# First feed-forward layer: roots as powers on GpSimd, later zeroing, and projection weights loaded later in two parts

## The edit

GpSimd computes the roots of the first layer as powers with exponent -0.5, one instruction for each half; the small VectorE instructions go. GpSimd's zeroing of `hb1` is split: the first half of the experts stays ahead of the roots, the second half stands behind the null biases of attention; the slope constants move ahead of it. The load of `w_all` is cut in two: the first part is issued once TensorE has done `first(1)`, the second once it has done the first step of `second`, ahead of the other attention loads. ScalarE's first rounding of these weights moves behind the relu of block 2, and the second waits for the second part. Filler products change from 4 wide and 10 narrow to 3 and 2 ahead of the roots, from 2 to 3 behind the first root, and from 4 to 2 behind `first(1)`.

```diff
--- before.py
+++ after.py
@@ -47,24 +47,6 @@
-def rsqrt_step(nc, k, out, v, tmp, tmp2):
...
@@ -206,6 +185,8 @@
             @block.sync
             def _(sp):
                 opening["sync"](sp)
+                sp.wait_ge(h_full, 2)
+                opening["sync_between"](sp)
                 sp.wait_ge(r_full, 1)
                 opening["sync_later"](sp)
 
@@ -223,7 +204,12 @@
                 nc.gpsimd.tensor_tensor(rstd[:, :], var[:, :], powers[:, :], ALU.pow).then_inc(rstd_ready, 1)
             if opening:
                 opening["gpsimd"](pool)
-                pool.wait_ge(rstd_ready, PARTS)
+                nc.gpsimd.memset(powers[:, :], -0.5).then_inc(powers_made, 1)
+                pool.wait_ge(powers_made, 1)
+                for q in range(PARTS):
+                    pool.wait_ge(var_ready, q + 1)
+                    nc.gpsimd.tensor_tensor(rstd[:, part(q)], var[:, part(q)], powers[:, part(q)], ALU.pow).then_inc(rstd_ready, 1)
+                pool.wait_ge(z_ready[1], 2)
                 opening["gpsimd_later"](pool)
 
         @block.tensor
@@ -231,8 +217,8 @@
             if opening:
                 opening["tensor"](pe)
             if opening:
-                keep_clock_wide(nc, ident, ps[7][:, :], 4)
-            keep_clock(nc, ident, ps[7][:, 0:P], 10 if opening else 4)
+                keep_clock_wide(nc, ident, ps[7][:, :], 3)
+            keep_clock(nc, ident, ps[7][:, 0:P], 2 if opening else 4)
             if measured:
                 pe.wait_ge(var_ready, 1)
                 keep_clock(nc, ident, ps[7][:, 0:P], 3)
@@ -240,7 +226,7 @@
                 keep_clock(nc, ident, ps[7][:, 0:P], 1)
             else:
                 pe.wait_ge(rstd_ready, 1)
-                keep_clock(nc, ident, ps[7][:, 0:P], 2)
+                keep_clock(nc, ident, ps[7][:, 0:P], 3)
 
             for q in range(PARTS):
                 pe.wait_ge(z_ready[q], 1 if measured else 2)
@@ -316,7 +302,7 @@
                 pe.wait_ge(g_by[by], PER)
             first(0)
             first(1)
-            keep_clock(nc, ident, ps[7][:, 0:P], 4 if opening else 2)
+            keep_clock(nc, ident, ps[7][:, 0:P], 2)
             second_of(0)
             first(2)
             second_of(1)
@@ -436,7 +422,7 @@
             for g in (0, 2):
                 keep_tokens("act", act, 1, g)
             if zeroed:
-                act.wait_ge(zeroed, 1)
+                act.wait_ge(zeroed, 2)
             for j in range(INNER_STEPS):
 
                 act.wait_ge(raw_ready, j + 1)
@@ -445,7 +431,7 @@
                     rows = slice(F * s, F * s + F)
                     ins = nc.scalar.activation(hb[rows, mine, s, :], raw[rows, mine, :], ACT.Relu)
                 ins.then_inc(h_by["act"], 1)
-                if opening and j == 1:
+                if opening and j == 2:
                     opening["scalar_between"](act)
             if opening:
                 opening["scalar_later"](act)
@@ -474,16 +460,11 @@
             def variance(q):
 
                 dve.wait_ge(chain[q], 1).then_inc(chain[q], -1)
-                nc.vector.tensor_scalar(var[:, part(q)], mv[:, part(q), 1], EPS, None, ALU.add).then_inc(chain[q], 1)
+                nc.vector.tensor_scalar(var[:, part(q)], mv[:, part(q), 1], EPS, None, ALU.add).then_inc(var_ready, 1)
                 if q:
 
                     dve.wait_ge(z_centred, q)
                 nc.vector.tensor_scalar(nm[:, :], mv[:, part(q), 0], -1.0, None, ALU.mult).then_inc(nm_ready, 1)
-
-            def root(q, k):
-
-                dve.wait_ge(chain[q], 1).then_inc(chain[q], -1)
-                rsqrt_step(nc, k, rstd[:, part(q)], var[:, part(q)], tmp[:, part(q)], tmp2[:, part(q)]).then_inc(rstd_ready if k == 7 else chain[q], 1)
 
             def normalised(q, first, count):
 
@@ -508,30 +489,13 @@
                 measure(0, 0, SIZE)
                 aggregate_part(0)
                 variance(0)
-                root(0, 0)
-                root(0, 1)
-                root(0, 2)
                 opening["tokens"](dve, 1)
-                measure(1, 0, 2)
-                root(0, 3)
-                measure(1, 2, 2)
-                root(0, 4)
+                measure(1, 0, SIZE)
                 aggregate_part(1)
-                root(0, 5)
-                variance(1)
-                root(0, 6)
-                root(1, 0)
-                root(0, 7)
-                root(1, 1)
                 dve.wait_ge(rstd_ready, 1)
                 normalised(0, 0, 1)
-                root(1, 2)
+                variance(1)
                 normalised(0, 1, 1)
-                root(1, 3)
-                root(1, 4)
-                root(1, 5)
-                root(1, 6)
-                root(1, 7)
                 dve.wait_ge(rstd_ready, 2)
                 normalised(1, 0, 2)
             by_group = lambda a, q: a[:, columns(q)].rearrange("p (n t) -> p n t", t=GROUP)
@@ -554,7 +518,7 @@
             if loaded:
                 dve.wait_ge(loaded[1], 2 * 16)
             if zeroed:
-                dve.wait_ge(zeroed, 1)
+                dve.wait_ge(zeroed, 2)
             done = 0
             for j in range(INNER_STEPS):
 
@@ -1430,9 +1395,12 @@
             sp.dma_start(nk[:, :, :], d["null_kv"].rearrange("h c d -> (h c) d").unsqueeze(1).to_broadcast([ROWS, 2, DH])).then_inc(small_loaded, 16)
             for to, name, loaded in ((w1, "W1", first_loaded), (b1, "b1", first_loaded), (w2, "W2", second_loaded), (b2, "b2", second_loaded)):
                 sp.dma_start(to[:], d[name]).then_inc(loaded, 16)
-            sp.dma_start(w_all[:, :, :, :], d["w_qkv"]).then_inc(qkv_loaded, 16)
+
+        def load_weights(sp):
+            sp.dma_start(w_all[:, 0:HALF, :, :], d["w_qkv"][:, 0:HALF, :, :]).then_inc(qkv_loaded, 16)
 
         def load_later(sp):
+            sp.dma_start(w_all[:, HALF:, :, :], d["w_qkv"][:, HALF:, :, :]).then_inc(qkv_later_loaded, 16)
             sp.dma_start(wo[:, :, :], d["w_out"]).then_inc(attention_loaded, 16)
             sp.dma_start(wqT[:, :, :], d["w_qT"]).then_inc(attention_loaded, 16)
             sp.dma_start(dist[:, :], d["dist"]).then_inc(attention_loaded, 16)
@@ -1442,25 +1410,25 @@
         def make_constants(pool):
 
             nc.gpsimd.iota(tie_i[:, :], [[0, 4 * P // GROUP], [1, GROUP]], base=0, channel_multiplier=0).then_inc(iota_done, 1)
-            nc.gpsimd.memset(ident[:, :], 0.0).then_inc(ident_zero, 1)
-            pool.wait_ge(ident_zero, 1)
+            nc.gpsimd.memset(ident[:, :], 0.0).then_inc(filled, 1)
+            pool.wait_ge(filled, 1)
             nc.gpsimd.affine_select(out=ident[:, :], in_=ident[:, :], compare_op=ALU.not_equal, fill=1.0, base=0, pattern=[[-1, P]], channel_multiplier=1).then_inc(ident_made, 1)
-            nc.gpsimd.memset(hb1[:, :, :, :], 0.0).then_inc(hb_zeroed, 1)
-
-        def make_attention_constants(pool):
             for h, m in enumerate(slopes):
                 nc.gpsimd.memset(slope_neg[:, h:h + 1], float(-m))
                 ins = nc.gpsimd.memset(slope_inv[:, h // 2, h % 2:h % 2 + 1], float(1.0 / m))
             ins.then_inc(slopes_made, 1)
-
-            nc.gpsimd.memset(blk[:, :], 1.0).then_inc(blk_step, 1)
-            pool.wait_ge(blk_step, 1)
-            nc.gpsimd.affine_select(out=blk[:, :], in_=blk[:, :], compare_op=ALU.is_ge, fill=0.0, base=0, pattern=[[-32, 4]], channel_multiplier=1).then_inc(blk_step, 1)
-            pool.wait_ge(blk_step, 2)
+            nc.gpsimd.memset(hb1[:, 0:NE // 2, :, :], 0.0).then_inc(hb_zeroed, 1)
+
+        def make_attention_constants(pool):
+            nc.gpsimd.memset(blk[:, :], 1.0).then_inc(filled, 1)
+            pool.wait_ge(filled, 2)
+            nc.gpsimd.affine_select(out=blk[:, :], in_=blk[:, :], compare_op=ALU.is_ge, fill=0.0, base=0, pattern=[[-32, 4]], channel_multiplier=1).then_inc(filled, 1)
+            pool.wait_ge(filled, 3)
             nc.gpsimd.affine_select(out=blk[:, :], in_=blk[:, :], compare_op=ALU.is_ge, fill=0.0, base=31, pattern=[[32, 4]], channel_multiplier=-1)
             pool.wait_ge(small_loaded, 3 * 16)
             for h, m in enumerate(slopes):
                 nc.gpsimd.tensor_scalar(null_bias[:, h // 2, :, h % 2, :], null_dist[:, :, :], float(m), None, ALU.mult)
+            nc.gpsimd.memset(hb1[:, NE // 2:, :, :], 0.0).then_inc(hb_zeroed, 1)
 
 
             pool.wait_ge(null_squared, 1)
@@ -1469,7 +1437,7 @@
             pool.wait_ge(null_step, 1)
             nc.gpsimd.tensor_tensor(nkn[:, :, :], nkn[:, :, :], row_scales[0:ROWS, :].unsqueeze(1).to_broadcast([ROWS, 2, DH]), ALU.mult).then_inc(null_step, 1)
             pool.wait_ge(null_step, 2)
-            for n, pairs in enumerate((slice(0, 4), slice(4, HP + 1))):
+            for n, pairs in enumerate((slice(0, HALF), slice(HALF, HP + 1))):
                 pool.wait_ge(qkv_high, n + 1)
                 nc.gpsimd.tensor_tensor(wl[:, pairs, :, :], w_all[:, pairs, :, :], wh[:, pairs, :, :].bitcast(F32), ALU.subtract)
```

(16 more changed lines are left out.)

## What the kernel has to compute

```python
x = x + 0.5 * ffn(layernorm(x), Wc, bc, W1, b1, W2, b2)
x = x + attention(layernorm(x), gamma, w_q, w_kv, null_kv, q_scale, k_scale, w_out)
x = x + 0.5 * ffn(layernorm(x), Wc, bc, W1, b1, W2, b2)

def layernorm(x, eps=1e-5):
    return (x - mean(x)) / sqrt(var(x) + eps)

def ffn(x, Wc, bc, W1, b1, W2, b2):
    grouped = x.reshape(b, s // 32, 32, d)
    logits = einsum('bntd,des->bntes', grouped, Wc) + bc + tie      # 32 experts x 4 sets
    perm = logits == max(logits, over the 32 tokens t)
    permuted = einsum('bntd,bntes->bnesd', grouped, perm)
    inner = relu(einsum('bnesd,esdf->bnesf', permuted, W1) + b1)
    result = einsum('bnesf,esdf->bnesd', inner, W2) + b2
    return einsum('bnesd,bntes->bntd', result, perm)
```

## Baseline

| | |
|---|---|
| median of 3 runs | 252.35 us (252.16 to 253.36) |
| the profiled execution's own time | 253.91 us |
| its span on the slowest core (7) | 251.9 us |
| spans of cores 0 to 7 | 250.0, 247.3, 249.7, 250.0, 247.9, 248.8, 249.1, 251.9 us |
| mean granted clock of cores 0 to 7 | 0.993, 0.993, 0.984, 0.986, 0.993, 0.986, 0.984, 0.979 |
| busy: PE, DVE, ACT, POOL | 232.9, 188.2, 157.9, 99.8 us |
| w_all: issued, landed | 6.31 us, 21.5 us later |
| b2, the last of the layer's weights: issued, landed | 5.11 us, 17.6 us later |

### Its profile

One profiled execution on the slowest core, in us unless ns is written; L12 is line 12 of the kernel. 1 busy time (PEld: TensorE's weight loads), 2 busy tenths in 40 slices (PEclk: granted clock), 3 DMA queues, 4 the chain that ended last, 5 costly groups with the idle time before them and its releaser, 6 DMA issues. The chain is left out here.

```text
span 251.9 us, 7389 instructions; the slowest of 8 cores (247.3 to 251.9 us)
## 1 busy us (share of the span) xinstructions
PE 232.9 (92%) x2795; PEld 203.9 (81%) x2795; DVE 188.2 (75%) x525; ACT 157.9 (63%) x409; POOL 99.8 (40%) x263
## 2 busy tenths in 40 slices
PE   6885999899769999999999999999999999978995
PEld 2564997899647979999988989988979889757893
DVE  3784466757699699988879799788989798445443
ACT  2434483366729959948949948948948678322321
POOL 7172629100849565662338148469055001010000
PEclk9999799979999999999999999999999999997999
DMA  7999170000000000000000000000000000000001
GB/s 152 255 307 337 33 246 3 3 1 0 0 4 0 0 4 3 1 4 0 3 3 0 3 0 5 1 3 3 0 3 1 3 0 3 3 1 0 5 3 42
DMA packets 3218, 9.03 MB, mean 36 GB/s; under 512 B 496, under 2 KB 2416, under 8 KB 2800
## 3 DMA queue, kind: packets, MB, share of 16 engines
q1 hardware_dynamic: 3184, 8.58, 11.4%
HBM read 8.31 MB, written 0.26 MB: 34 GB/s over the span
## 5 line engine op out<-in xcount | busy, mean ns | idle before, releaser
L1112 ACT ACTIVATE a_prob<-a_prob,a_neg_max 128x1024 f32<-128x1024 f32 (+3 forms) x64 | 53.2, 836 | 25.9 <-DVE a_neg_max L1232 25.8
L1232 DVE CUSTOM_DVE_ANT_0 a_prob<-a_ring,dist,a_null_min 128x512 f32<-128x512 f32 (+1 forms) x64 | 44.7, 740 | 7.5 <-PE a_ring L970 7.0
L978 PE MATMUL a_ring<-ident,a_prob 128*128 128x128 f32 x320 | 42.9, 275 | 0.0
L996 PE MATMUL a_outT<-a_probT,a_v 128*64 128x128 f32 x640 | 38.9, 275 | 0.0
L996 PEld LDWEIGHTS a_outT<-a_probT,a_v 128*64 128x64 f32 x640 | 34.6, 137 | 4.2 <-issue 3.2
L978 PEld LDWEIGHTS a_ring<-ident,a_prob 128*128 128x128 f32 x320 | 35.5, 140 | 2.9 <-issue 1.7
L1105 ACT COPY a_probT<-a_ring 128x512 f32<-128x512 f32 (+1 forms) x56 | 27.6, 557 | 4.0 <-PE a_ring L978 3.9
L861 POOL TENSOR_TENSOR a_unit<-a_vectors,a_rnorm 128x512 f32<-128x512 f32 x22 | 22.5, 1043 | 17.0 <-DVEq L1285 15.9
L885 POOL TENSOR_TENSOR a_square<-a_vectors 128x512 f32<-128x512 f32 x21 | 22.4, 1083 | 9.4 <-DVE a_probT L1218 4.7
L1027 PE MATMUL a_ring<-wh,a_xh 128*128 128x256 f32 (+2 forms) x72 | 24.2, 336 | 0.0
L1218 DVE COPY a_probT<-a_ring 128x512 f32<-128x512 f32 (+1 forms) x40 | 22.2, 577 | 2.7 <-PE a_ring L978 2.4
(11 more groups left out here) (189 smaller groups left out, 468.2 us busy)
## 6 DMA issues: line engine op xcount, KB each, us to landing
w<-in_W SPq DMA_DIRECT2D x2, 2048.0 KB, 13.5
w_all<-in_w_qkv SPq DMA_DIRECT2D x1, 1728.0 KB, 21.5
x<-in_x SPq DMA_DIRECT2D x2, 256.0 KB, 4.1
wo<-in_w_out SPq DMA_DIRECT2D x1, 512.0 KB, 5.1
wqT<-in_w_qT SPq DMA_DIRECT2D x1, 512.0 KB, 6.4
dist<-in_dist SPq DMA_DIRECT2D x1, 512.0 KB, 8.3
out_x<-x SPq DMA_DIRECT2D x2, 128.0 KB, 1.9
small<-in_small SPq DMA_DIRECT2D x1, 69.5 KB, 3.9
```

The source lines that it names most:

```text
L978: ins = nc.tensor.transpose(bank[:, P * (j % 4):P * (j % 4) + P], prob[t][:, h, P * j:P * j + P], ident[:, :])
L996: ins = nc.tensor.matmul(outT[own[h], P * t:P * t + P], v[pair % 3][:, j, own[h]], probT[t][:, h, P * j:P * j + P], start=(j == 0), stop=( ...
L1112: nc.scalar.activation(p, p, ACT.Exp, bias=neg_max[a][:, t, h:h + 1], scale=-1.0, accum_out=row_sum[a][:, t, h:h + 1]).then_inc(exp_done[t ...
L1232: nc.vector.tensor_tensor_reduce(out=prob[t][:, h, first:end], in0=bank[:, 0:end - first], in1=dist[:, N - wide(t) + first:N - wide(t) + e ...
```

## Forecast, written ahead of the run

VectorE's chain was taken to set the path to the gather, then TensorE's gap the first layer: 2.5 + 2.3 + 1.3 + 0.3 = 6.4 us, less about 0.8 waiting, 5.6 us off; 246.8 us, range 244.4 to 249.8.

## On the chip

The kernel now needs 1.0% less time.

The changed kernel takes 0.9895 of the time before (95% interval 0.9871 to 0.992), some 2.7 us less; 5.6 us were forecast. The medians of the 20 runs each, 250.59 and 253.94 us, lie further apart, because the ratio leaves out slow runs, in which one die lags behind the other or the time is over 1.5% above the fastest (up to 284.35 us). The comparison's own runs of the kernel before have a median above the first three (252.35 us), from which the forecast of 246.8 us was made.

What follows compares the result with a forecast made beforehand.

Steps and rivals of the forecast that it cites:

- Gathered tokens 2.5 us earlier: Path to the gather: roots as GpSimd powers come sooner than VectorE's, so gathered tokens stand about 2.5 us earlier.
- The gap of 2.3 us goes, because the projection weights no longer fill the DMA engines: Middle of the first layer: TensorE's 2.34 us "issue" stop, read as instructions late behind that load, should vanish.
- The clock's fall goes, 1.3 us: Second layer's sixteen records behind the gap, 3.04 us at granted clock 0.53: without the gap no fall, 1.3 us gained.
- Two filler products fewer, 0.3 us: TensorE's fillers: two filler products fewer give 0.3 us.
- Weights at 20 to 21 us: Second layer's weights: last part, landing at 22.7 us before, lands perhaps at 20 to 21 us without the other load.
- The 0.8 us set aside for waiting: Start of the second layer: it can't start before its weights, so about 0.8 us are lost in waiting.
- Some fetches may meet the moved loads: Counted against the gain: some instruction fetches may still meet the moved loads; no size given.
- The late zeroing: GpSimd: half the zeroing moves behind the biases and should end near 18 us, just ahead of the first biases' sums.

## Looking back

### Why the forecast of 5.6 us was wrong: the gap stayed

The main cause: in the middle of the first layer TensorE crosses into its next block of instructions, and that block comes late, because the DMA engines are busy with data. Loading the projection weights later brought the block 2.4 us earlier (its packet ends at 21.08 us in the median core; before it was 23.47, and 23.17 with the loads alone put back), but the earlier roots brought TensorE to the same place 2.2 us earlier. So the stop stayed, 1.71 us in the median where it was 2.13: the two gains overlap instead of adding up. With the projection weights loaded as before and all else changed, the earlier roots gave nothing (1.0003 of the time before, 0.997 to 1.0036), with a stop of 3.75 us in the median core. With the loads alone changed the time was 0.9938 (0.9904 to 0.9972), and with both together 0.9895 (0.9871 to 0.992), 2.7 us less.

- **"Gathered tokens 2.5 us earlier": right.** A power on GpSimd took 1.02 and 1.11 us and the second root came at 9.29 instead of 11.42 us; the first layer starts at 19.64 instead of 21.84 us in the median core, 2.2 us earlier.
- **"The gap of 2.3 us goes, because the projection weights no longer fill the DMA engines": this is the step that failed.** The mechanism was right (instructions behind data), the culprit incomplete. The layer's own W2 fills the DMA engines as well. The gap is 0.83 to 2.56 us in the changed kernel, 1.71 in the median where it was 2.13: 0.4 us gained of 2.3. The block's packet now begins within 0.4 us of W2's landing on every core (on core 6 W2 landed at 20.68 us, the packet ran from 20.83 to 21.81, and TensorE went on at 23.04). By subtracting the whole gap from a schedule that had been moved forward by 2.2 us, the sum counted the same time twice: the gap's end moved by 2.4 us, not by the 4.8 us that the two terms ask for.
- **"The clock's fall goes, 1.3 us": failed with it.** Before, sixteen records of the second layer ran at 2.91 to 3.36 us on four cores; now three cores, with gaps of 2.03, 2.25 and 2.56 us, still take 2.81 to 2.96 us, against 1.95 to 1.98 on the rest. On one of them the granted clock is 0.50 of 2.4 GHz from 24 to 26 us. Not every long gap did it: before, the core with a gap of 2.69 us ran them in 1.95 us. In the kernel with only the loads moved, where the gap is at most 0.15 us, they take 2.02 us on all eight.
- **"Two filler products fewer, 0.3 us": right, a little low.** From the first of these fillers to the first product of the second layer it was 1.00 us and is now 0.55, on a core at full clock.
- **"Weights at 20 to 21 us": too early.** The last part landed at 22.1 us in the median core before and lands at 21.5 us now; taking 1.7 MB out of the list behind it saved half a microsecond, not 1.7 to 2.7. The 0.8 us set aside for waiting on them weren't needed either: the second layer started at 23.39 us in the median, behind the stop and not behind its weights.
- **"Some fetches may meet the moved loads": named, not priced.** On the slowest core a second gap of 0.90 us stands at 27.9 us, among the later loads. When 1 MB of W2 was moved behind the first block of products (with ScalarE's rounding later as well), the first gap vanished on all cores and 2.49 to 4.19 us came back at this second place on six of them, on the slowest with the DMA share at 0.99 and no engine at work; the time was 0.9978 (0.9951 to 1.0005). On the two cores that met neither gap attention started at 40.66 and 41.04 us, 5.3 and 4.9 us before the old median of 45.98: by these two, the forecast's 5.6 us is about what a schedule without gaps would be worth. No kernel here reached it on all cores.
- **The late zeroing: harmless, as forecast.** It ended at 18.09 us, and the first relu ran at 21.24.
- **Not forecast: ScalarE's moved rounding.** It puts the relu of block 3 late, so TensorE waits 0.25 to 0.86 us ahead of the last steps on seven cores, where before one core of eight waited, for 0.37 us. On the eighth, the slowest, GpSimd's subtraction (29.21 to 32.65 us) runs over VectorE's relu, which took 3.19 us instead of 0.29, and TensorE stood for 1.81 us (32.90, just behind the relu's end at 32.80; the row says "issue"). With the rounding behind block 3 both waits went, but the subtractions then ended late, at 41.89 us on one core, TensorE waited 0.90 us instead of 0.38 ahead of attention on every core, and the time stayed at 0.9898 (0.9857 to 0.9939, 4 runs).

Two readings of the traces show that the stop is one of instructions. The first is its end: this gap stands on 33 of the 48 cores traced (all eight of four kernels, one with the loads alone moved, none with W2 in two), and on each of them TensorE goes on 0.93 to 1.55 us after the end of a 16 KiB packet of instructions, and the DMA engines can be idle by then. The second is its place. Before the change it comes behind the 83rd record of the first layer's products. The change takes eight filler products out ahead of it, two records each, and the gap comes behind the 99th, 16 later. Counted over all of TensorE's instructions in the trace (weight loads, products and semaphores), 443 stand ahead of the product behind the gap in every one of the 33. The second gap has 699 ahead of it wherever it opens, and a third, on three cores with the loads alone moved, has 955: 256 more each time. The Trainium skill, Runtime: NRT & Kernel Launch, section Instruction fetch mechanics, says that a sequencer refills its instructions over its own DMA queue in blocks of 256; the spacing and the queue in these traces agree. The same section calls the cost of crossing a block mostly hidden; in these runs it was between nothing and 5.59 us, so here the measurement decides.

The long relu beside GpSimd's subtraction fits the Trainium skill, SBUF — State Buffer, section Who interferes with whom, as far as its rule goes that VectorE's two-port operations and GpSimd block each other whole, whoever comes first: GpSimd began at 29.21 us and the relu at 29.61 us, and the relu took 3.19 us against 0.29 us on the seven other cores.

What stays open: at what moment the next block is asked for. The traces show that its packet begins only once TensorE has gone on in the block before it, by 0.83 to 7.57 us at this crossing over all cores of the six kernels. If it is asked for right at the crossing, which no run settles, a load issued about then can go ahead of it; why two cores of eight escaped that with W2 in two isn't shown. A kernel in which all later loads wait until that block has come wasn't tried. How much of the 0.9895 against the 0.9938 of the loads alone is the roots' can't be told finely, since the intervals overlap.

### What to carry to other kernels

Suspect a late block of instructions behind an idle time with "issue", at a fixed count of instructions and beside or just behind a DMA share near 1; a packet of kind instruction that ends about 1.3 us ahead of the gap's end confirms it. Find every load that is under way when that packet is due, not only the last in the list, before counting the gap as gained. Work ahead of such a gap can be sped up without any gain until the gap's end moves too, and a load moved away from one block's arrival may hold the next. Don't add a shift of the schedule and the removal of a wait whose end is tied to something else.

### What the runs showed of the hardware

- A late block of instructions held TensorE for up to 5.59 us while data loads ran. Where the DMA engines had been free (share 0.28 from 16 to 20 us, in a kernel with 1 MB less in the first list), no gap shows at the same place.
- TensorE's instructions come in packets of 16 KiB on a queue of their own, and places where it can stop lie 256 instructions apart (443, 699 and 955 from the start). It goes on 0.93 to 1.55 us after the packet's end.
- The gap ends behind the data, not with it: on core 6 of the changed kernel the layer's last weights landed at 21.64 us and the block of instructions at 21.81, the DMA share is 0.00 from 22 to 24 us, and the products go on only at 23.04 us.
- VectorE's relu over 32 x 256 took 3.19 us beside a GpSimd subtraction and 0.29 us without it.
